# State-space layer: the residual joins the output bank by an identity product on TensorE, and ScalarE copies the bank out

## What was changed

The residual of the group is added to bank 7 by a product with the identity that now opens the bank, ahead of the bias row. ScalarE copies the finished bank into the residual at c = 1, behind the decays and before the silus. VectorE only takes the statistics.

```diff
-AT_GATE, AT_OUT, AT_RESID = 1, 1, 2
+AT_GATE, AT_OUT, AT_ANSWER, AT_STATS = 1, 1, 1, 2
...
+            def answer(g):
+                act.wait_ge(ssm_ps, g + 1)
+                act.activation(resid[:, bass.ds(GB * g, GB), :], ps[0:S, 7, :].rearrange("p (b d) -> p b d", b=GB),
+                               ACT.Copy).then_inc(resid3_ready, 1)
...
+                    if before and c == AT_ANSWER:
+                        answer(g - 1)
...
+            answer(GROUPS - 1)
...
-            def add_resid(g):
-                dve.wait_ge(ssm_ps, g + 1)
-                r = resid[:, bass.ds(GB * g, GB), :]
-                dve.tensor_tensor(r, ps[0:S, 7, :].rearrange("p (b d) -> p b d", b=GB), r, ALU.add).then_inc(resid3_ready, 1)
+            def statistics(g):
                 dve.wait_ge(resid3_ready, g + 1)
                 for q in range(GB):
                     dve.bn_stats(stats[:, GB * g + q, :], resid[:, GB * g + q, :]).then_inc(stats_done, 1)
...
-                    if before and c == AT_RESID:
-                        add_resid(g - 1)
+                    if before and c == AT_STATS:
+                        statistics(g - 1)
...
-            add_resid(GROUPS - 1)
+            statistics(GROUPS - 1)
...
             def skip(g, par, r):
                 if r == 0:
+                    pe.matmul(ps[0:S, 7, 0:GB * D].rearrange("p (b d) -> p b d", b=GB), ident[0:S, 0:S],
+                              resid[:, bass.ds(GB * g, GB), :], start=True, stop=False, skip_group_check=True)
                     pe.matmul(ps[0:S, 7, 0:GB * D].rearrange("p (b d) -> p b d", b=GB), ones2[:, 0:S],
-                              outskip_b.unsqueeze(1).broadcast_to([2, GB, D]), start=True, stop=False, skip_group_check=True)
+                              outskip_b.unsqueeze(1).broadcast_to([2, GB, D]), start=False, stop=False, skip_group_check=True)
```

## What the kernel has to compute

```python
xr = x @ in_proj_w.T + in_proj_b
x_in, res = jnp.split(xr, 2, axis=-1)
...
xc = jax.nn.silu(xc)
ssm = xc @ x_proj_w.T + x_proj_b
delta, Bp, Cp = jnp.split(ssm, [DTRANK, DTRANK + DSTATE], axis=-1)
delta = jax.nn.softplus(delta @ dt_proj_w.T + dt_proj_b)
dA = jnp.exp(delta[..., None] * A)
dBu = delta[..., None] * Bp[:, :, None, :] * xc[..., None]
_, ys = jax.lax.associative_scan(op, (dA, dBu), axis=1)
y = (ys * Cp[:, :, None, :]).sum(-1)
y = y + xc * D_param
y = y * jax.nn.silu(res)
return y @ out_proj_w.T + out_proj_b + (x @ skip_proj_w.T + skip_proj_b)
...
h = h + _L1_attn_ref(_layernorm(h, axis=-1), ...)
h = h + _L1_ffn_ref(_layernorm(h, axis=-1), ...)
```

## Baseline

| | before |
|---|---|
| median of 3 runs | 747.88 us (744.7 to 751.26) |
| profiled execution | 745.19 us, span 743.2 us |
| TensorE products | 662.8 us busy (89%) |
| VectorE | 508.4 us busy (68%) |
| ScalarE | 370.8 us busy (50%) |
| GpSimd | 295.4 us busy (40%) |
| mean granted TensorE clock | 0.971 |

### Its profile

The page is one execution under the profiler, slowest core; times in us unless marked ns, Lnnn a source line. Parts: engine busy times, 40 slices in busy tenths (PEclk is TensorE's granted clock), DMA queues, the critical chain, the costliest instruction groups (busy, mean ns, idle before and its releaser), DMA issues. The chain is left out here.

```text
span 743.2 us, 12680 instructions
## 1 busy us (share of the span) xinstructions
PE 662.8 (89%) x4153; PEld 482.3 (65%) x4153; DVE 508.4 (68%) x1319; ACT 370.8 (50%) x839; POOL 295.4 (40%) x249
## 2 busy tenths in 40 slices
PE   7799999998999998999996689899899985888785
PEld 5578888886566698999994556566566562444343
DVE  0678888887551225444215779999999999975986
ACT  0366676775311112222212666866866864724774
POOL 0011111110016103211211059889888886850526
PEclk9999999999999999999998899999999998998999
DMA  9900000000316137678624202202202202000003
GB/s 255 348 9 1 0 0 0 0 1 26 104 52 215 31 89 283 209 237 273 219 105 115 100 2 101 100 2 101 100 0 101 100 1 100 1 0 1 0 2 99
DMA packets 21007, 64.80 MB, mean 87 GB/s; under 512 B 4287, under 2 KB 12643, under 8 KB 16995
## 3 DMA queue, kind: packets, MB, share of 16 engines
q1 hardware_dynamic: 18851, 58.48, 23.3%
q0 software_dynamic: 2112, 5.77, 2.5%
HBM read 57.53 MB, written 6.70 MB: 86 GB/s over the span
## 5 line engine op out<-in xcount | busy, mean ns | idle before, releaser
L1368 DVE TENSOR_TENSOR_SCAN arena<-ps,arena 128x452 f32<-128x452 f32 x128 | 133.7, 1087 | 7.0 <-ACT ps L833 2.2
L531 POOL TENSOR_TENSOR arena<-arena 128x904 f32<-128x904 f32 x64 | 124.5, 1946 | 32.9 <-DVE arena L1368 28.6
L833 ACT ACTIVATE ps<-arena,sh_w 128x448 f32<-128x448 f32 x128 | 78.9, 631 | 57.5 <-DVE arena L1368 57.2
L1694 PE MATMUL ps<-work,arena 128*128 128x128 f32 x704 | 82.7, 276 | 2.5 <-DMA arena<-in_ex_w 2.5
L606 ACT ACTIVATE work<-ps,work 113x113 f32<-113x113 f32 x256 | 68.4, 395 | 31.0 <-DVE work L975 31.0
L1694 PEld LDWEIGHTS ps<-work,arena 128*128 128x128 f32 x704 | 80.9, 192 | 3.3 <-ACT work L680 2.8
L1358 DVE TENSOR_TENSOR arena<-arena,ps 128x904 f32<-128x904 f32 x64 | 69.0, 1079 | 10.2 <-PE ps L1867 10.1
L975 DVE CUSTOM_DVE_ANT_0 ps<-ps,const 113x113 f32<-113x113 f32 x256 | 60.5, 315 | 14.4 <-PE ps L1493 14.4
L470 POOL TENSOR_TENSOR xT<-work 128x452 f32<-128x452 f32 x16 | 15.1, 942 | 136.1 <-DVE work L961 136.1
L577 POOL DMA_INDIRECT answers_e<-work,slot_token x22 | 21.5, 979 | 116.3 <-DVE work L1145 116.0
L1885 PE MATMUL ps<-arena,const 128*128 128x452 f32 x96 | 43.5, 576 | 13.0 <-POOL arena L531 13.0
(11 more groups left out here) (269 smaller groups left out, 1350.0 us busy)
## 6 DMA issues: line engine op xcount, KB each, us to landing
arena<-in_ex_w SPq DMA_DIRECT2D x22, 1024.0 KB, 5.4
arena<-c_rows SPq DMA_DIRECT2D x8, 1808.0 KB, 6.5
arena<-in_ex_w SPq DMA_DIRECT2D x8, 512.0 KB, 7.6
rows_in<-xn SPq DMA_DIRECT2D x4, 448.0 KB
xn<-answers_e SPq DMA_DIRECT2D x4, 448.0 KB
out<-resid SPq DMA_DIRECT2D x8, 224.0 KB
arena<-in_patches SPq DMA_DIRECT2D x3, 576.0 KB, 6.1
sh_w<-in_sh_w SPq DMA_DIRECT2D x1, 1536.0 KB, 12.0
```

The source lines that it names most:

```text
L531: pool.tensor_tensor(read[kp], state[kp], c_all[par][:, 2 * c:2 * c + 2, :].unsqueeze(2).broadcast_to([P, 2, KT, N]), ALU.mult)\
L833: act.activation(decay_ps(n)[:, :, 1:], delta[par].rearrange("p k (b s) -> p (k b) s", b=GB)[:, :, 1:], ACT.Exp, scale=a_neg[:, 2 * c + n: ...
L1368: dve.tensor_tensor_scan(state[kp][:, n].rearrange("p k s -> p (k s)"), decay_ps(n).rearrange("p q s -> p (q s)"), drive[kp][:, n].rearran ...
L1694: last = pe.matmul(ps[:, bank, m * ETILE:(m + 1) * ETILE], held, xgT[par][:, k, :], start=k == 0, stop=k == KT - 1, skip_group_check=True)
```

## Expected

The prediction took each group to be bound by a loop through GpSimd's reads, TensorE's reductions and projections and ScalarE's copies, not by VectorE. It summed 747.9 + 2.5 + 1 - 0.4 to about 751 us, range 746.0 to 755.5.

## On the chip

Run time went up by 0.68%.

The change makes the kernel a little slower: 751.17 us against 746.71 us, medians of 15 runs each, ratio 1.0068 (95% interval 1.0049 to 1.0088). By the ratio that is about 5.1 us of 746.7, between 3.7 and 6.6; the two medians are 4.5 us apart. The ratios in this document are of fast runs alone, so they need not equal the quotient of two medians.

The account below looks back on a forecast made before the run.

Parts of the forecast that it names:

- The freed add turns into waiting: VectorE's residual add, 0.665 us per group, is removed; most of it becomes waiting, as VectorE idles 0.64 us before the next group.
- The late spread: Identity product on TensorE ahead of chunk 5's spread: VectorE's product starts 0.9 us late, 0.3 to 0.5 us per pass remaining.
- ScalarE's copy: Copy out of PSUM ahead of table loads and silus: about 0.6 us against 0.41 us slack, projections slip about 0.2 us.
- The sum over the groups: Over seven groups, the delay at VectorE's product adds 2 to 3.5 us; 2.5 us entered the total.
- The gain of 0.4 us in the group with the early layer norm: In the group where VectorE computes the early layer norm, 0.4 us is taken off the total.
- The last group, about 1 us: In the last group the bias row lies on the chain with 1.04 us; the identity product adds about 1 us there.

## Review

### Why the prediction was right, and where it was not

The measured outcome is a slowdown of 0.68% (0.49 to 0.88), 751.17 us against 746.71; forecast were 751.0 us within 746.0 to 755.5, and a change of under 1%. That the middle of the forecast came within 0.2 us is partly luck: it started from a time before of 747.88 us, the median of three runs, 1.2 us above the later median, and gave the change 3.1 us where the ratio gives 3.7 to 6.6.

The main cause is the place of the identity product in TensorE's fixed order: it stands ahead of the spread of B for chunk 5 (the product that lays the rows of B over the partitions), which VectorE wants at once. With the product moved behind that spread, and all other work the same, a group takes 28.35 us in place of 28.70, against 28.34 with no product, and the kernel 747.31 us, ratio to before 1.0017 (0.9982 to 1.0052). With two products ahead of the spread a group takes 29.54 us and the kernel 754.92. The two medians with the product ahead and behind are 3.9 us apart, and in the profiles the layer accounts for as much: 1.47 us in six groups (176.70 against 175.23) and 2.42 us in the last one and its end (39.44 against 37.02). Of these 2.42 us the product takes 0.85, and 1.57 are a stretch in which TensorE ran at a lower clock. Each kernel was profiled once, so whether the place of the product brings that stretch is not shown.

- **The freed add turns into waiting: right.** The forecast said that VectorE's 0.665 us is off the path, since VectorE idles 0.64 us at the end of each group. With the add gone, no product, and the copy cut to 4 channels, six group intervals sum to 174.52 us, against 174.51 before, and the kernel took 744.54 us, ratio 0.9974 (0.9941 to 1.0008).
- **The late spread: right in mechanism, and in size for most groups.** The forecast was a delay of 0.9 us at chunk 5's product, of which 0.3 to 0.5 us a group comes through after the spare 0.64. The start of that product moved from 17.88 to 18.87 us into the group. With the product alone (VectorE copying, ScalarE as before) a group takes 28.67 us against 28.23: 0.44 us, and the kernel 750.56. Not every group pays as much: with the whole change the six intervals grew by 0.10, 0.60, 0.47, 0.45, 0.45 and 0.12 us. Behind it stands TensorE's order: the spread did not pass the product. The Trainium skill, page "PSUM — Partial Sum Buffer", section "Engine vs sequencer instructions", states that matrix products start and complete in program order; the trace agrees, the spread starting at 534.91 us behind the products that start at 531.87 and 532.91.
- **ScalarE's copy: right in sign, too large, and not in the sum.** The forecast was that 0.6 us of copy doesn't fit into ScalarE's slack of 0.41 us, so that the group slips by about 0.2 us; the sum had no term for it and gave no reason. The copy took 0.60 us. With the copy and no product, what ScalarE does behind the decays (it copies the low-rank input of delta) starts 13.32 us into the group in place of 13.20, and a group takes 28.34 us against 28.23, 0.11 us. Over six groups the kernel with the copy and no product needs 1.17 us more than before (175.68 against 174.51), 0.57 of it in one group, and the kernel with the copy and the moved product 0.72 us more (175.23). On top of the product ahead of the spread the full copy adds only 0.28 us (176.70 against 176.42 with 4 channels), so leaving it out of the sum did little harm, by luck. That both delays end in the same wait of VectorE at chunk 5 fits this, but no run shows it by itself. The copy does leave a visible mark, 1.35 us of idle time ahead of chunk 3's scans, most of which costs nothing.
- **The sum over the groups: right, at the lower end.** 2 to 3.5 us over seven groups were forecast and 2.5 taken; the six intervals grew by 2.19 us, 174.51 to 176.70, and the one ahead of them is 31.40 us in both kernels.
- **The gain of 0.4 us in the group with the early layer norm: wrong.** The sum took 0.4 us off for the group in which VectorE also computes a layer norm, as if most of its freed add came back there. That group grew from 33.54 to 33.66 us, and with only the add gone it took 33.53: nothing came back. Why not, no run shows. In VectorE's order the add stands at chunk 2 and the layer norm at chunk 4, so the time may be lost in a wait between them.
- **The last group, about 1 us: right in size, in part by luck.** The forecast put the whole product there, as the bias row lies on the chain that ends last. The group with its end grew from 38.44 to 39.44 us, and the product is 0.85 us of it; here too only its place costs, since moved behind the spread it costs nothing (37.02 us with it and without it). The rest is TensorE's clock: a low stretch of 1.33 us vanished early in the group and one of 1.57 us appeared at its end. The windows below give these numbers, after and then before, and then the kernel without the product. Each first line ends where the last reduction begins, each second line at the last statistics. Behind the length of a window stand the busy times of TensorE, its weight loads, VectorE, ScalarE and GpSimd; the first number behind them is the granted clock (1.00, 0.71 and so on).

```profile
635.95:669.42 33.47, 27.50 (x118) 14.84 (x116) 28.98 (x31) 18.01 (x31) 24.29 (x15) 1.00 0.00 1
669.42:675.39 5.97, 5.96 (x18) 3.52 (x19) 0.63 (x1) 0.60 (x1) 0.00 (x0) 0.71 0.00 0
```

```profile
632.86:666.81 33.95, 27.39 (x116) 15.51 (x114) 29.67 (x32) 17.75 (x30) 24.29 (x15) 0.95 0.00 1
666.81:671.30 4.49, 4.49 (x19) 2.57 (x20) 1.32 (x2) 0.00 (x0) 0.00 (x0) 1.00 0.00 0
```

```profile
634.73:667.35 32.62, 26.93 (x116) 14.58 (x115) 28.98 (x31) 18.02 (x31) 24.28 (x15) 0.99 0.00 1
667.35:671.75 4.40, 4.40 (x18) 2.51 (x19) 0.63 (x2) 0.60 (x1) 0.00 (x0) 1.00 0.00 0
```

The product is 33.47 - 32.62 = 0.85 us; the early low stretch 33.95 - 32.62 = 1.33; the late one 5.97 - 4.40 = 1.57; the copy in place of the add gives back 0.09 (4.49 - 4.40). Together 0.85 - 1.33 + 1.57 - 0.09 = 1.00. The clock terms are differences between kernels, so each holds whatever else differs in its window. That a low stretch stood early in the last group before, the clock of four microseconds there shows (0.59; in the kernel after, the mean over 639.95 to 667.95 us is 1.00):

```profile
648.86:652.86 4.00, 4.00 (x18) 3.31 (x18) 2.64 (x3) 1.23 (x2) 3.74 (x3) 0.59 0.00 0
```

On the product's length, the Trainium skill, page "FP8 and Floating Point Precision", section "TensorE Precision Notes", states that a true FP32 product takes four passes through the array. An estimate from that, four times 512 columns at 2.4 GHz, is 0.85 us, and the difference of the two windows agrees; the starts of two such products in a row lie 0.95 us apart in the trace of the kernel with two.

What stays open: the layer explains 2.19 + 1.00 = 3.19 us of a measured 3.7 to 6.6. The profiles differ by 2.7 us more at the end of the feed-forward layer (24.09 us from 726.01 to the end after, 21.36 us from 721.84 before), where the granted clock is 0.71 after and 0.95 before:

```profile
726.01:748.00 21.99, 17.23 (x84) 11.22 (x83) 14.22 (x24) 11.09 (x8) 13.78 (x16) 0.71 0.30 84
```

```profile
721.84:743.00 21.16, 13.21 (x84) 8.67 (x83) 14.23 (x23) 11.09 (x8) 13.64 (x16) 0.95 0.31 88
```

But the kernel with neither addition, whose median was 744.54 us, was also profiled with a clock of 0.71 there, and that with the product moved behind the spread with 0.65, while that with the product ahead and the copy on VectorE had 0.95. So this stretch doesn't follow the change, and one profile of each kernel doesn't tell how often it falls where. The 3.1 us that the forecast gave to the change is what the layer shows; what makes up the rest stays open.

### What to carry to other kernels

When work is moved to an engine, look at what stands right behind it in that engine's order and when its reader wants it, more than at how full the engine is: here a product of about 1 us fitted into a TensorE that was 93% busy (26.43 of 28.35 us), one chunk later, and cost about 0.4 us a group where it had been put. Work taken from an engine that waits at the end of every pass can buy nothing but longer waits, however busy that engine looks: VectorE was busy 26.5 of 28.2 us here, and with its add gone the groups took as long as before.

### What the runs showed of the hardware

One stretch of TensorE at a lower clock stood elsewhere after the change. In the profile after, the four filler products (products whose result nobody reads) ahead of the last output projection took 1.78 us in place of 1.02, and the projection's eight records (L1908; L1901 before) 2.86 us in place of 1.98. The timelines, before and then after:

```profile
667.67 1.02 PE L1437 MATMUL ps<-identb 128*128 128x512 bf16 x4
...
668.56 1.98 PE L1901 MATMUL ps<-sh_w,arena 128*113 128x256 f32 x8
```

```profile
670.29 1.78 PE L1442 MATMUL ps<-identb 128*128 128x512 bf16 x4
...
671.87 2.86 PE L1908 MATMUL ps<-sh_w,arena 128*113 128x256 f32 x8
```

The three profiles with one product ahead of the spread show it (granted clock 0.69 to 0.71 in that stretch, a mix of the levels of 1.2 and 2.4 GHz, the full rate being 1.00). The five others don't, that with the product one chunk later and that with two products among them. So the product's work as such doesn't bring it. What TensorE did just before is much the same: it was busy 3.15 of 6.40 us up to 669.40 after, and 3.64 of 6.80 us up to 666.80 before. Each kernel was profiled once, so it may be chance where such a stretch falls in the time; the cause wasn't tried. It costs 1.6 us where it falls on the path, nearly what the product alone costs in six groups (176.35 - 174.51 = 1.84 us, from the kernel with the copy on VectorE).

The copy on ScalarE needed no table load of its own: between the decays and the silus there is the one load of 1.28 us that was there before. Before and then after:

```profile
522.36 1.28 ACT L791 ACT_TABLE_LOAD   x1
```

```profile
524.90 1.28 ACT L791 ACT_TABLE_LOAD   x1
```

The Trainium skill, page "ScalarE: Activation LUTs", section "Table sets: the hidden batching unit", states that copy is in every table set; the trace agrees, the copy at 524.29 us running ahead of that load.
